# A mixture-of-experts stage whose router picks are applied to the inputs of the experts

**Profiler page.** The page is one execution under the profiler, slowest core; times in us unless marked ns, Lnnn a source line. Parts: engine busy times, 40 slices in busy tenths (PEclk is TensorE's granted clock), DMA queues, the critical chain, the costliest instruction groups (busy, mean ns, idle before and its releaser), DMA issues. The chain is left out here.

```text
span 2025.5 us, 43463 instructions
## 1 busy us (share of the span) xinstructions
PE 1657.3 (82%) x15300; PEld 658.1 (32%) x15300; DVE 1350.7 (67%) x1920; ACT 1358.4 (67%) x2705; POOL 1163.7 (57%) x1334
## 2 busy tenths in 40 slices
PE   6699997868999969867777777667775695899999
PEld 2255554215555522312222222122221221233333
DVE  4588885237888832689999999999999315112111
ACT  6588886665888865876676777666763677454554
POOL 4756663245667540589999999999998404000000
PEclk9899998998999989977677667766665898899999
DMA  2000000000000000455665566556652000000000
GB/s 76 4 6 8 6 5 2 1 3 2 8 5 8 3 1 0 100 128 122 138 137 116 122 137 136 117 122 138 136 117 57 21 0 1 5 13 13 9 13 17
DMA packets 58825, 103.97 MB, mean 51 GB/s; under 512 B 18496, under 2 KB 37504, under 8 KB 58496
## 3 DMA queue, kind: packets, MB, share of 16 engines
q1 hardware_dynamic: 58624, 101.32, 22.1%
HBM read 84.26 MB, written 17.03 MB: 50 GB/s over the span
## 5 line engine op out<-in xcount | busy, mean ns | idle before, releaser
L1450 POOL TENSOR_TENSOR mb_hc<-mb_hst,mb_crep 128x396 f32<-128x396 f32 x512 | 516.2, 1026 | 40.5 <-DVE mb_hst L1406 35.5
L1406 DVE TENSOR_TENSOR_SCAN mb_hst<-mb_da,mb_carry,mb_dr 128x396 f32<-128x396 f32 x448 | 472.0, 1054 | 0.0
L1270 ACT ACTIVATE mb_da<-mb_rep,a_t 128x396 f32<-128x396 f32 x512 | 304.7, 619 | 153.5 <-DVE mb_hst L1406 146.5
L1392 DVE TENSOR_TENSOR mb_dr<-mb_rep,mb_brep 128x396 f32<-128x396 f32 x512 | 294.2, 575 | 5.8 <-issue 5.8
L1220 PE MATMUL mb_ysum<-mb_hc,pack_mamba 128*32 128x396 f32 x1024 | 161.1, 713 | 109.8 <-POOL mb_hc L1450 109.3
L1636 ACT ACTIVATE me_hid<-me_ps,pack_moe 128x396 f32<-128x396 f32 x256 | 137.3, 587 | 141.1 <-PE me_ps L1584 141.1
L463 POOL TENSOR_TENSOR at_km<-at_kf,pack_base 128x784 f32<-128x784 f32 x128 | 192.6, 1516 | 44.0 <-ACT at_kf L708 42.7
L1208 PE MATMUL mb_brep<-mb_bc,pack_mamba 32*128 32x396 f32 x256 | 157.4, 704 | 30.6 <-DVE mb_dr L1392 30.0
L870 DVE TENSOR_TENSOR at_scores<-at_scores,bias 128x784 f32<-128x784 f32 x128 | 125.5, 981 | 78.5 <-PE at_scores L558 76.0
L738 ACT ACTIVATE at_pt<-at_tp 98x512 f32<-98x512 f32 x256 | 137.6, 589 | 28.4 <-PE at_tp L570 28.3
L882 DVE TENSOR_TENSOR at_e<-at_scores,at_mx 128x784 f32<-128x784 f32 x128 | 124.8, 975 | 10.1
(11 more groups left out here) (196 smaller groups left out, 3143.4 us busy)
## 6 DMA issues: line engine op xcount, KB each, us to landing
mb_rep<-dt_rows SPq DMA_DIRECT2D x128, 396.0 KB, 6.4
mb_crep<-c_rows SPq DMA_DIRECT2D x128, 198.0 KB, 8.4
dt_rows<-mb_dtu SPq DMA_DIRECT2D x32, 396.0 KB, 2.4
out_dram<-me_tok SPq DMA_DIRECT2D x32, 99.0 KB
tx_w<-txt_w_dram SPq DMA_DIRECT2D x12, 129.0 KB, 2.1
pack_swin<-swin_dram SPq DMA_DIRECT2D x2, 649.5 KB, 5.6
pack_mamba<-mamba_dram SPq DMA_DIRECT2D x1, 1040.5 KB, 8.3
pack_moe<-moe_dram SPq DMA_DIRECT2D x1, 977.0 KB, 4.6
```

The source lines that it names most:

```text
L1270: act.activation(da[:, g % DAB, :], rep[:, k % 2, w % 4, 0, :], ACT.Exp, scale=p["A"][:, w:w + 1]).then_inc(decay, 1)
L1392: dve.tensor_tensor(dr[g % DRB][:, :CH], rep[:, k % 2, w % 4, 1, :], brep[g4 % 2][:, :CH], ALU.mult).then_inc(driven, 1)
L1406: dve.tensor_tensor_scan(hst[:, g % HSB, :], da[:, g % DAB, :], dr[g % DRB][:, :CH], before, ALU.mult, ALU.add).then_inc(scanned, 1)
L1450: pool.tensor_tensor(hc[:, g % HCB, :], hst[:, g % HSB, :], crep[:, k % 2, w // 4, :], ALU.mult).then_inc(hc_done, 1)
```

**Old kernel.**

| what | value |
|---|---|
| median of three runs | 2030.83 us |
| the profiled execution | 2027.31 us, span 2025.5 us |
| mean granted TensorE clock | 0.86 |
| first matmul of the experts (score of chunk 0) | starts at 1723.50 us |
| first `up` matmul | starts at 1729.95 us |
| one `up` in two successive chunks, same expert | starts at 1851.72 and 1869.89 us: 18.17 us a chunk |
| TensorE from 1800 to 1850 us | busy 50.00 us of 50, granted clock 1.00 |
| ScalarE, VectorE, GpSimd in the same stretch | busy 25.34, 8.66 and 0.00 us |
| DMA share in the same stretch | 0.04 |

**Reference program.**

```python
def _L0_ffn_ref(x, Wg, bg, W1, b1, W2, b2):
    B, S, D, E, H, K = (4, 1024, 64, 8, 128, 2)
    gate_scores = x @ Wg + bg
    _, idx = jax.lax.top_k(gate_scores, K)
    mask = jax.nn.one_hot(idx, E, dtype=x.dtype).sum(axis=-2)
    xf = x.reshape(-1, Dv)
    mf = mask.reshape(-1, E)
    h = jax.nn.gelu(jnp.einsum('td,edh->teh', xf, W1) + b1[None], approximate=False)
    y = jnp.einsum('teh,ehd->ted', h, W2) + b2[None]
    out = jnp.einsum('ted,te->td', y, mf)
    return out.reshape(Bv, Sv, Dv)
```

**Modification.** The inputs of the experts are multiplied by the picks, so that `up` sees zeros for an expert that was not picked. GpSimd does this multiplication (`xm`), eight tiles a chunk. For that the picks, which are one row for each expert and half, go to device memory by a transfer and come back spread over 64 partitions each (`spread`). The pair of bf16 matmuls in `up` goes. An expert that was not picked then leaves the constant `gelu(b1) @ W2` in the sum: these constants are computed once (`leaks`), their sum over all experts is subtracted at the end (`closing`), and each expert's own is added to its row of `b2`, so that a picked expert gets it back. The matrix of `b2` is split into three bf16 terms in three groups of eight rows, and the picks are repeated over these rows, so that its matmul is in bf16. The router's weights are multiplied by `pairs` once (`fold`), so that one matmul gives the differences directly, and the score matmul and ScalarE's copy of the scores go. The router now runs two chunks ahead. In the diff, removed lines that stand in the listing above are mostly left out.

```diff
-        sc, tie = sb("sc", [2 * NE, CH]), sb("tie", [P, CH])
+        tie = sb("tie", [P, CH])
         bt = sb("bt", [P, CH], BF16)
-        pick, left = sb("pick", [P, 2, CH]), sb("left", [P, 2, CH], BF16)
+        pick = sb("pick", [P, 2, CH])
+        pick_bf = sb("pick_bf", [P, 3, CH], BF16)
+        terms, rest, part_bf = sb("terms", [P, 3, P]), sb("rest", [P, P]), sb("part_bf", [P, 2, P], BF16)
+        b2_bf = sb("b2_bf", [P, P], BF16)
+        spread = sb("spread", [P, 2, NE, CH])
+        xm = sb("xm", [P, XB, CH])
         hid = sb("hid", [P, 4, 2, CH])
         tok = sb("tok", [T, 2, 4, P])
+        w_diff, b_diff = sb("w_diff", [P, P]), sb("b_diff", [P, 1])
+        leak, leak_rows, closing = sb("leak", [P, NE]), sb("leak_rows", [P, NE, C]), sb("closing", [P, 1])
...
             @block.tensor
             def _(pe):
...
+                def fold():
+                    pe.matmul(ps[0][:, :P], p["wg_rows"], p["pairs"], start=True, stop=True)
+                    pe.matmul(ps[1][:, 0:1], p["pairs"], p["bg"], start=True, stop=True).then_inc(folded, 1)
+                def leaks():
+                    pe.wait_ge(ready, CREDIT + 2)
+                    for half in range(2):
+                        for ex in range(NE):
+                            pe.matmul(ps[2][halves[half], C - C * half:2 * C - C * half], leak_rows[:, ex, :], p["w2"][:, ex, :],
+                                      start=(ex == 0), stop=(ex == NE - 1))
+                    for half in range(2):
+                        for ex in range(NE):
+                            m = pe.matmul(ps[7][halves[half], 0:1], p["w2"][:, ex, :], leak[:, ex:ex + 1],
+                                          start=(ex == 0), stop=(ex == NE - 1))
+                    m.then_inc(folded, 1)
+                def differences(c):
+                    pe.wait_ge(ready, CREDIT + 1)
+                    pe.wait_ge(beats, CREDIT + c)
+                    pe.matmul(ps[0][:, :CH], w_diff[:, :], xn[:, c * CH:(c + 1) * CH], start=True,
+                              stop=True).then_inc(diff_mm, 1)
+                def ranks(c):
+                    pe.wait_ge(beats, CREDIT + c + 1)
+                    pe.wait_ge(picked_bf, CREDIT + c)
+                    pe.matmul(ps[1][:, :CH], core.rank_all, bt[:, :], start=True, stop=True).then_inc(rank_mm, 1)
                 def up(c, ex):
...
+                    g = c * NE + ex
+                    pe.wait_ge(masked, CREDIT + g + 1)
+                    pe.wait_ge(gelued, CREDIT + 2 * (g + 1 - 2))
+                    for half in range(2):
+                        m = pe.matmul(ps[UP[ex % 2][half]][:, :CH], p["w1"][halves[half], ex, :],
+                                      xm[halves[half], g % XB, :], start=True, stop=True)
+                    m.then_inc(up_mm, 1)
+                def down(c, ex):
                     g = c * NE + ex
                     if ex == 0:
...
-                        m = pe.matmul(ps[UP[ex % 2][half]][:, :CH], core.left_of[halves[half], ex, :],
...
+                        pe.wait_ge(ready, CREDIT + 3)
                         pe.wait_ge(turned_out, CREDIT + c - 1)
-                        pe.matmul(ps[SUM[c % 2]][:, :CH], p["b2"], pick[:, c % 2, :], start=True, stop=False)
+                        pe.wait_ge(picked_bf, CREDIT + c + 1)
+                        pe.matmul(ps[SUM[c % 2]][:, :CH], b2_bf[:, :], pick_bf[:, c % 3, :], start=True, stop=False)
                     pe.wait_ge(gelued, CREDIT + 2 * (g + 1))
                     for half in range(2):
                         m = pe.matmul(ps[SUM[c % 2]][halves[1 - half], :CH], p["w2"][:, ex, :], hid[:, ex % 4, half, :],
...
                         m = pe.transpose(ps[SUM[c % 2]][0:T, t * P:(t + 1) * P], x[:, first:first + T], core.ident[:, :])
                     m.then_inc(turned, 1)
...
+                fold()
+                differences(0)
+                ranks(0)
+                differences(1)
+                leaks()
+                ranks(1)
                 for g in range(NCH * NE + LAG):
                     c, ex = g // NE, g % NE
                     if c < NCH:
                         up(c, ex)
                     if g >= LAG:
                         down((g - LAG) // NE, (g - LAG) % NE)
...
+                    if ex == DIFF_AT and c + 2 < NCH:
+                        differences(c + 2)
+                    if ex == RANK_AT and c + 2 < NCH:
+                        ranks(c + 2)
                     if ex == TURN_AT and 1 <= c < NCH:
                         turn(c - 1)
                 turn(NCH - 1)
+            @block.gpsimd
+            def _(pool):
+                for c in range(NCH):
+                    pool.wait_ge(got[c % 2], 32 * (c // 2 + 1))
+                    for ex in range(NE):
+                        g = c * NE + ex
+                        pool.wait_ge(up_mm, CREDIT + g + 1 - XB)
+                        pool.tensor_tensor(xm[:, g % XB, :], xn[:, c * CH:(c + 1) * CH], spread[:, c % 2, ex, :],
+                                           ALU.mult).then_inc(masked, 1)
             @block.scalar
             def _(act):
                 act.preload_act_table(ACT.Gelu)
...
+                act.activation(leak[:, :], p["b1"], ACT.Gelu).then_inc(leaked, 1)
+                with act.Fori(0, NCH) as c:
                     for ex in range(NE):
                         act.wait_ge(up_mm, CREDIT + c * NE + ex + 1)
                         act.wait_ge(down_mm, CREDIT + c * NE + ex + 1 - 4)
                         for half in range(2):
                             act.activation(hid[:, ex % 4, half, :], ps[UP[ex % 2][half]][:, :CH], ACT.Gelu,
                                            bias=p["b1"][:, ex:ex + 1]).then_inc(gelued, 1)
...
             @block.vector
             def _(dve):
...
+                def compare(c):
+                    dve.wait_ge(diff_mm, CREDIT + c + 1)
+                    dve.wait_ge(rank_mm, CREDIT + c)
+                    dve.tensor_scalar(tie[:, :], ps[0][:, :CH], b_diff[:, :], core.tie_wins[:, :], ALU.is_equal,
+                                      ALU.mult).then_inc(tied, 1)
+                    dve.wait_ge(tied, CREDIT + c + 1)
+                    dve.scalar_tensor_tensor(out=bt[:, :], in0=ps[0][:, :CH], scalar=b_diff[:, :], in1=tie[:, :],
+                                             op0=ALU.is_gt, op1=ALU.add).then_inc(beats, 1)
+                def choose(c):
+                    dve.wait_ge(rank_mm, CREDIT + c + 1)
+                    if c >= 2:
+                        dve.wait_ge(put[c % 2], 32 * (c // 2))
+                    dve.tensor_scalar(pick[:, c % 2, :], ps[1][:, :CH], 2.0, None, ALU.is_lt).then_inc(picked, 1)
+                    dve.wait_ge(down_mm, CREDIT + (c - 3) * NE + 1)
+                    dve.tensor_scalar(pick_bf[:, c % 3, :], ps[1][:, :CH], 2.0, None, ALU.is_lt).then_inc(picked_bf, 1)
...
+                dve.wait_ge(folded, CREDIT + 1)
+                dve.tensor_scalar(b_diff[:, :], ps[1][:, 0:1], -1.0, None, ALU.mult)
+                dve.tensor_copy(w_diff[:, :], ps[0][:, :P]).then_inc(ready, 1)
+                compare(0)
+                dve.memset(leak_rows[:, :, :], 0.0).then_inc(leaked, 1)
+                choose(0)
+                dve.wait_ge(leaked, CREDIT + 2)
+                for t in range(3):
+                    m = dve.tensor_copy(leak_rows.rearrange("p e c -> p (e c)")[:, NE * t:NE * t + (NE - 1) * (C + 1) + 1:C + 1],
+                                        leak[:, :])
+                m.then_inc(ready, 1)
+                compare(1)
+                choose(1)
+                dve.wait_ge(folded, CREDIT + 2)
+                for half in range(2):
+                    rows, cols = slice(C * half, C * half + 32), slice(C - C * half, 2 * C - C * half)
+                    m = dve.tensor_tensor(p["b2"][rows, cols], p["b2"][rows, cols], ps[2][rows, cols], ALU.add)
+                m.then_inc(split, 1)
+                dve.wait_ge(split, CREDIT + 1)
+                dve.tensor_copy(part_bf[:, 0, :], p["b2"]).then_inc(split, 1)
+                dve.wait_ge(split, CREDIT + 2)
+                dve.tensor_copy(terms[:, 0, :], part_bf[:, 0, :]).then_inc(split, 1)
+                dve.wait_ge(split, CREDIT + 3)
+                dve.tensor_tensor(rest[:, :], p["b2"], terms[:, 0, :], ALU.subtract).then_inc(split, 1)
+                dve.wait_ge(split, CREDIT + 4)
+                dve.tensor_copy(part_bf[:, 1, :], rest[:, :]).then_inc(split, 1)
+                dve.wait_ge(split, CREDIT + 5)
+                dve.tensor_copy(terms[:, 1, :], part_bf[:, 1, :]).then_inc(split, 1)
+                dve.wait_ge(split, CREDIT + 6)
+                dve.tensor_tensor(terms[:, 2, :], rest[:, :], terms[:, 1, :], ALU.subtract).then_inc(split, 1)
+                dve.wait_ge(split, CREDIT + 7)
+                dve.tensor_scalar(rest[:, :], terms[:, 0, :], p["third"][:, 0:1], None, ALU.mult).then_inc(split, 1)
+                dve.wait_ge(split, CREDIT + 8)
```

(127 more changed lines are left out.)

**Outcome.** Change in run time: -1.7%.

The kernel after the change takes 1996.73 us (median of four runs, 1995.45 to 1997.75) against 2030.96 us (four runs, 2030.12 to 2031.13) for the kernel before: a ratio of 0.9833, with a 95% interval from 0.9817 to 0.9848. That is 34.2 us less; the forecast was 43 us less.

What follows compares the result with a forecast made beforehand. The prediction took TensorE to bound the expert stage, a chunk being the sum of its steps. Saving 3.45 us of 18.17 us a chunk gave 2030.8 - 55 + 12, about 1988 us, 8 times in 10 between 1976 and 2004 us.

Steps and rivals of the forecast that it cites:

- TensorE stays the bound: Expert stage: TensorE busy all the time; GpSimd's multiplications (8.2 us) and the spreading (9 us) fit beside 14.7 us a chunk.
- The masked tiles: Masked inputs of `up`: with the router two chunks ahead, the mask should be there some microseconds before it is needed.
- The score matmul: Score matmul on TensorE in the expert stage: removed, saving 0.77 us a chunk.
- the bias matmul: fp32 matmul of the pick biases, 0.86 us: becomes one bf16 matmul at 0.26 us, saving 0.6 us a chunk.
- The masking pair: Pairs of masking matmuls on TensorE: eight removed a chunk, saving 8 x 0.26 = 2.1 us.
- The start: First `up` waits for the picks' way (2.4 + 9 us) and one multiplication (1 us), less a shorter router: about 12 us.
- The sum: Whole kernel: 55 us saved over 16 chunks, 12 us lost at the start, 2030.8 - 55 + 12, about 1988 us.

**Why the prediction was nearly right, and where it was too large.**

The main cause of the gain is the work taken from TensorE, which sets the pace of the expert stage before and after. A chunk fell from 18.17 to 15.48 us: by their steps, about 1.36 us come from the matmuls that masked the experts, 0.77 us from the score matmul and 0.58 us from the bias matmul. From the first `up` to the end the stage fell by 43.6 us; a later start of the first `up` gives back 11.2 us of it.

**TensorE stays the bound: right.** The forecast held that GpSimd's multiplications and the spreading transfers fit beside TensorE's work. The multiplications took 1026 ns each, 8.2 us a chunk, and a spreading transfer landed 8.1 us after its issue (median), the two of a chunk going side by side. With both left out of the changed kernel, and `up` reading its inputs unmasked, a chunk took the same 15.48 us, and TensorE was busy all the time in the middle of the stage either way. The masked tiles were forecast to be there some microseconds ahead; in the chunk looked at it was about 4.0 us, although GpSimd itself waited about 2.2 us for its spread picks.

**The score matmul (0.77 us) and the bias matmul (0.6 us): right.** The score is gone, and the bias step fell from 0.86 to 0.28 us. Neither was taken out alone; with the measured price of the masking pair the two make up the rest of what a chunk lost.

**The masking pair, 8 x 0.26 us a chunk: too large, and the step that failed.** Each `up` had two bf16 matmuls behind it that masked the experts that were not picked. The forecast took the distance from this pair's start to the start of `down` as the price of the pair. Of these 0.26 us, 0.09 us belong to the change from the weights of `up` (64 rows by 128 columns) to those of `down` (128 by 64), which has to be made without the pair as well. In the changed kernel an `up` takes 0.86 us until the next step, where it took 0.77 us ahead of the pair. With the pair alone taken out of the kernel before, a unit of `up` and `down` fell from 1.85 to 1.68 us, 0.17 us, and the kernel from 2029.94 us (the median of seven runs beside it) to 2011.25 us. The pair is thus worth 8 x 0.17 = 1.4 us a chunk, and the forecast was too large by 8 x 0.09 x 16 = 11.5 us. With the right price the chunk's saving is 1.36 + 0.77 + 0.58 = 2.71 us, and 2.69 was measured.

That the switch is a real price, and not a delay by the masked tiles, was shown twice: without the pair, the kernel before, which has no masked tiles, had the same 0.86 us, and order alone moved it: with two `up`s and then two `down`s in the changed kernel, two units (a unit is one `up` and one `down`) fell from 3.36 to 3.01 us and the kernel from 1996.73 to 1974.17 us, with no matmul removed. A step that follows one of its own kind costs 0.67 us; the two switches of a unit cost (0.86 - 0.67) + (0.82 - 0.67) = 0.34 us together. The unit before, with two switches and the pair, is 2 x 0.67 + 0.34 + 0.17 = 1.85 us, as measured. The traces show weights loaded ahead within one kind of step and not across a switch. They show them loaded ahead from the ranks to the transposes too (weights of 128 rows by 128 and by 99 columns), and not from the bias matmul (128 by 128) to `down` (128 by 64), so it is not the rows alone that matter. The Trainium skill, in "TensorE: Matmul & The Clock Gate", section "The mechanism", says that TensorE pulls a weight load ahead of running matmuls when it targets row groups that don't conflict, or the background weight buffer. The traces agree that loads are pulled ahead; they also show it for steps on the same rows, where the section lists overlap only for row groups that differ: a `down` after a `down` uses all 128 rows, and two of its loads, 0.14 us together, run under the matmuls. What in the array holds the load back at a switch no run here shows.

**The start, 12 us later: right in the sum, with two small misses that offset each other.** The way of the first picks to memory and back, and the first multiplication, took 1.76 + 10.3 + 1.07 = 13.1 us, where 12.4 us were forecast. The router ahead of that way was 1.9 us shorter, and not only a little: the first picks were sent off 4.55 us after the stage's first matmul, where the first `up` had started 6.45 us after it. So the first `up` came 11.2 us later after the stage's start than before. With the masking left out of the changed kernel it came 6.4 us earlier, 11.27 us after the stage's first matmul instead of 17.68 us. The other 4.8 us of the 11.2 us are the new start's own work, the leak matmuls above all, which lay beside the wait for the masks, as forecast. To the bias matmul ahead of the first `down` the masking cost 7.6 us.

**The sum.** 55 - 12 = 43 us were forecast. With the pair at its right price it is 43.0 - 11.2 = 31.8 us, beside 34.2 us between the medians and 31.0 us between the profiles, which also differ by 1.4 us in the work ahead of the experts.

**What to carry to other kernels.**

The distance from one step's start to the next is what a sequence costs, not what the step is worth when it goes: ask which neighbours then meet, and whether the weights of the one can still be loaded under the other. Before matmuls are taken out, it is worth counting the changes of weight shape in TensorE's order; here, putting like beside like gave 22.6 us by a change of the order alone, about two thirds of what the whole change gave. The masking that goes through memory and an idle engine was free here while the chunks ran, with about 4.0 us to spare in the chunk looked at, but the first chunk pays for the way, 7.6 us between the two profiles.

**What the hardware showed that was not expected.**

- A change between `up` and `down` costs TensorE about 0.17 us on average (0.34 us for the two of a unit, by the steps of 0.86, 0.82 and 0.67 us), a quarter of the 0.67 us that such a step takes after one of its own kind.
- Spreading 1,584 KB in every chunk (all transfers at 114 GB/s and a DMA share of 0.53, where they were at 13 GB/s and 0.06 without the masking), beside GpSimd at more than half its time, did not slow TensorE: a chunk took 15.48 us with and without, and an `up` 0.87 us.
- VectorE's two comparisons grew by about 60 ns where a constant became a value for each partition (the mean of the comparison for ties from 630 to 691 ns, of the second comparison from 570 to 630). VectorE has time to spare here, and no run looked at this alone.
